# Gated delta-rule layer with a ternary feed-forward: first state and first output of every head copied by ScalarE, and a new hand-written order of stages

## Chip, cores and metric

One Trainium2 chip, all 8 cores. Each core computes one sequence of the batch of 8 by itself, with no traffic between cores. The metric is the device time in microseconds of the slowest core; lower is better.

## The reference, cut to what matters

The input is x of shape 8 x 512 x 256. A first layer projects it to q, k, v and z for 16 key heads (128 wide) and 32 value heads, so two value heads share one key head. q, k and v pass a causal convolution of 4 taps and a silu, q and k are normalized, and the gated delta rule runs over chunks of tokens:

```
T = inverse(eye - M)                      # M: strictly lower, k_beta k^T * decay, one for each chunk and head
v_prime = kcd_i @ state                   # kcd: T (k_beta exp g)
vn = v_i - v_prime
out = (q_i * exp(g_i)) @ state + attn @ vn
state = state * exp(g_last) + (k_i * exp(g_last - g_i))^T @ vn      # state is zero before the first chunk
```

The result is multiplied by silu(z), normalized for each head, and projected by W_out; then come a residual and a layer norm. The second part is a feed-forward of 1,024 hidden units with ternary weights (sign by a threshold at half the mean magnitude), again with residual and layer norm. For the first chunk of a head the state is zero: the new state is only the update, and the output is only attn @ vn. Those are the two plain copies of which the change speaks.

## The kernel before, in words

A core goes through 16 heads (a key head with its two value heads), each with 512 tokens in 4 chunks of 128, so 8 units of 128 x 128 a head. Three heads are under way at once: head s+1 or s+2 is projected and prepared, head s has its 8 triangular systems inverted, head s-1 runs the recurrence, and s-2 is projected by W_out and added.

Stages are functions for each engine, and a stage name such as `t_mm` or `conv` belongs to one engine's block. Their order is written out by hand in three lists, START (line 136, the first heads), ORDER (line 87, one steady head, with an offset for the head that each stage works on) and TAIL (line 196, the last heads and the feed-forward). `schedule` (line 290) joins them, and `steps` (line 308) lets every engine issue its own stages in that common order. So each list gives five queues, TensorE, ScalarE, VectorE, GpSimd and SyncE (which issues the DMAs), and each of them runs in order, with semaphore waits ahead of a stage. Nothing else decides what comes first.

What a head does, with the names of the stages and their lines:

- `load_raw` (565), `split_high` (VectorE, 1153, the cast at 1162) and `split_low` (GpSimd, 1383, at 1388) bring its weights as a rounded part and a rest. `project` (651, matmuls at 679) makes K, Q, V0, V1 in two PSUM banks in turn, `project_z` (683, at 701) z in two halves, in the same two banks. The projection of the next head's K waits for z's first half to be read, that of Q for its second.
- `tap` (ScalarE, 950, at 960) and three `conv` (VectorE, 1169, at 1174) are the convolution, `silu` (962) follows, `turn` (705) transposes, `squares` (977), `rnorm` (1395) and `spread` (721) normalize. `decay` (999, at 1005) takes the exponentials of three heads at once, in seven groups.
- `gram` (729) and `system` and `attn` (1189, 1195, at 1186) form the systems; `rounded`, `u_first` and `t_first` (1007, 1203, 1211) begin the inversion. Its six levels are each `p_mm` (750), `p` (the factor, VectorE, 1217, at 1222), `t_mm` (761), `u_mm` (767), `t_copy` and `u_copy` (ScalarE, 1012 and 1016). `resid_mm` (777), `resid` (1225), `fix_mm` (785), `fix` (1231) make one correction.
- For each chunk: `ks_mm` (793), `residual` (1237, at 1242 and 1248), `y` (808), `y_copy` (1020, at 1026), `update_mm` (821), `state` (1253), `qs_mm` (799), `q_part` (1028, at 1034), `intra_mm` (834), `out` (`output`, 1266).
- `gate`, `o_square`, `o_rnorm`, `o_norm`, then `o_turn` (838, at 847), `x_copy` (1045, at 1048), `x_low` (1279, at 1282), `out_mm` (850, at 860), `added` (1286). `load_wout`, `wo_split_high` and `wo_split_low` (line 1393) bring its weights.

Before the change `state` and `out` are VectorE's in all four chunks. In chunk 0 they copy a PSUM bank, [128, 256] fp32, to `st` and to `xo`:

```
nc.vector.tensor_copy(st[:, :, :].rearrange("p h d -> p (h d)"), upd_at).then_inc(st_ready.sem, 1)      # line 1258
nc.vector.tensor_copy(xo[:, 0, :, :].rearrange("p h d -> p (h d)"), qs_at).then_inc(o_ready.sem, 1)     # line 1273
```

`warm` (608) issues groups of matmuls on ones in the first stretch, whose result nobody reads. The feed-forward's weights are made ternary beside heads 3 to 11; `ff_abs` (line 1050) sums the magnitudes on ScalarE, in heads 3, 6 and 9, behind `u_copy(1)`.

Of the kernel before, what the change touches and what calls it, by code (L numbers as in the profile page):

```python
# [82 lines left out]
def at(offset, *stages):  # L83
# [4 lines left out]
    at(-1, ("intra_mm", 0), ("out", 0)) + at(0, ("p", 0), ("p_mm", 0)) + at(1, ("split_low", 1), ("silu", K), ("project", Q))  # L88
    + at(-1, ("ks_mm", 1)) + at(0, ("vt", 1), ("t_mm", 0)) + at(-2, ("x_low", g1)) + at(3, ("load_raw", 0))
    + at(0, ("u_mm", 0), ("turn", V0)) + at(-2, ("gate", g1)) + at(1, ("conv", K, 2)) + at(0, ("t_copy", 2))  # L90
    + at(-1, ("qs_mm", 1)) + at(0, ("u_copy", 2)) + at(-1, ("residual", 1)) + at(0, ("p_mm", 1)) + at(1, ("split_low", 2))
    + at(-1, ("y", 1)) + at(3, ("column", g1)) + at(1, ("conv", Q, 1)) + at(-1, ("y_copy", 2), ("o_square", g0))
    + at(2, ("split_high", 0)) + at(0, ("rnorm", Q), ("p", 1)) + at(-2, ("out_mm", g1)) + at(0, ("t_mm", 1), ("u_mm", 1))
    + at(-1, ("update_mm", 1)) + at(0, ("diagonal", g0), ("diagonal", g1)) + at(-1, ("intra_mm", 1), ("wo_split_high", 0))
    + at(0, ("p_mm", 2)) + at(1, ("conv", K, 3)) + at(-2, ("o_rnorm", g1)) + at(-1, ("state", 1)) + at(1, ("squares", K))
    + at(4, ("load_rows", 0)) + at(1, ("tap", V0)) + at(-2, ("o_norm", g1)) + at(0, ("turn", V1), ("p", 2), ("t_copy", 3))
    + at(-1, ("ks_mm", 2)) + at(0, ("kw", 0)) + at(-1, ("q_part", 2)) + at(1, ("key_tokens", 0)) + at(-1, ("out", 1))
    + at(0, ("t_mm", 2), ("u_mm", 2)) + at(-1, ("residual", 2), ("qs_mm", 2), ("y", 2)) + at(0, ("p_mm", 3))
    + at(1, ("turn", K), ("project", V0)) + at(3, ("mask_row", g0)) + at(-2, ("added", g1)) + at(1, ("conv", Q, 2))
    + at(0, ("u_copy", 3)) + at(-1, ("update_mm", 2)) + at(2, ("split_high", 1)) + at(1, ("tap", V1), ("conv", Q, 3))  # L100
    + at(0, ("p", 3)) + at(-1, ("state", 2)) + at(0, ("t_copy", 4)) + at(1, ("silu", Q), ("conv", V0, 1))
    + at(0, ("t_mm", 3), ("p", 4)) + at(-1, ("y_copy", 3), ("residual", 3)) + at(0, ("u_copy", 4)) + at(-1, ("x_copy", g0))
    + at(1, ("keys", 0), ("conv", V1, 1)) + at(-1, ("q_part", 3)) + at(0, ("low", g0)) + at(1, ("project", V1))
    + at(0, ("t_copy", 5), ("u_copy", 5)) + at(3, ("mask_row", g1)) + at(1, ("decay", 0)) + at(-1, ("out", 2))
    + at(0, ("p", 5), ("p_mm", 4), ("u_mm", 3)) + at(1, ("conv", V1, 2)) + at(-1, ("ks_mm", 3), ("x_low", g0))
    + at(1, ("conv", V0, 2), ("squares", Q)) + at(-1, ("o_square", g1)) + at(1, ("spread", 0)) + at(0, ("t_mm", 4))
    + at(1, ("rounded", g0)) + at(-1, ("intra_mm", 2), ("out", 3)) + at(2, ("split_high", 2)) + at(-1, ("y", 3))
    + at(1, ("conv", V0, 3)) + at(0, ("p_mm", 5)) + at(1, ("conv", V1, 3)) + at(-1, ("added", g0)) + at(1, ("z", g0))
    + at(0, ("u_mm", 4)) + at(-1, ("o_turn", g0)) + at(0, ("resid", g0)) + at(1, ("rounded", g1)) + at(-1, ("wo_split_low", 0))
    + at(4, ("column", g0)) + at(-1, ("qs_mm", 3)) + at(0, ("t_mm", 5), ("resid", g1)) + at(1, ("system", g0))  # L110
    + at(0, ("u_mm", 5)) + at(1, ("z", g1)) + at(0, ("y_copy", 0)) + at(-1, ("intra_mm", 3), ("out_mm", g0))
    + at(1, ("silu", V0)) + at(2, ("tap", K)) + at(1, ("attn", g0)) + at(0, ("resid_mm", g0), ("resid_mm", g1))
    + at(1, ("system", g1)) + at(0, ("fix", g0)) + at(1, ("turn", Q)) + at(0, ("fix", g1)) + at(1, ("gram", g0), ("gram", g1))
    + at(-1, ("x_copy", g1)) + at(0, ("fix_mm", g0), ("residual", 0)) + at(-1, ("gate", g0)) + at(1, ("silu", V1))
    + at(2, ("tap", Q)) + at(0, ("fix_mm", g1)) + at(1, ("t_copy", 0), ("rnorm", K)) + at(-1, ("o_rnorm", g0))
    + at(1, ("u_first", g0), ("project_z", g0), ("project_z", g1)) + at(-1, ("o_norm", g0)) + at(1, ("vt", 0))
    + at(0, ("y", 0)) + at(2, ("project", K)) + at(1, ("attn", g1)) + at(0, ("low", g1), ("q_part", 1))
    + at(1, ("t_first", g0)) + at(2, ("split_low", 0)) + at(1, ("u_first", g1), ("u_copy", 0), ("t_first", g1))
    + at(0, ("state", 0), ("y_copy", 1), ("update_mm", 0)) + at(2, ("conv", K, 1)) + at(1, ("t_copy", 1), ("u_copy", 1))
    + at(-1, ("o_turn", g1)) + at(0, ("load_wout", 0))  # L120
# [1414 lines left out]
```

## Time and profile before

| what | value |
| --- | --- |
| median of 3 runs | 574.66 us (572.99 to 576.14) |
| profiled execution's own time | 576.32 us |
| its span on the slowest core (core 1) | 574.5 us; cores 567.9 to 574.5 |
| TensorE / VectorE / ScalarE / GpSimd busy | 538.6 / 502.9 / 439.0 / 376.8 us |
| HBM traffic | 29.43 MB read, 0.59 MB written |

A span runs from a core's first instruction to its last; the execution's time has 1.8 us more around it. Busy time of TensorE (PE) is that of matmuls, each until its result has landed, so that rows of matmuls in a row overlap; PEld is its weight loads. DVE is VectorE, ACT ScalarE, POOL GpSimd. A bracket at the end of a timeline row gives the time for which the engine sat idle ahead of it and what released it.

### The profile page before, as it was taken

The numbers are of one execution on the slowest core, as the hardware profiler recorded it, in microseconds if no ns is written. First come the engines' busy times: TensorE is split into PE (matmuls) and PEld (weight loads), VectorE is DVE, ScalarE is ACT, GpSimd is POOL, SyncE is SP. The second block draws the span as 40 slices with busy tenths as digits, with TensorE's granted clock in tenths as the row PEclk, the third lists the DMA queues.
The fourth block names the chain that finished last, engine by engine and source line by source line (L and its number), as shares of the span: only waits on it lengthen the run. The fifth ranks groups of instructions, "written<-read, shape, count | busy, mean of one in ns | idle before, by whom it ended". The sixth has DMA issues, their size and how long they took to land.

```text
span 574.5 us, 15808 instructions; the slowest of 8 cores (567.9 to 574.5 us)
## 1 busy us (share of the span) xinstructions
PE 538.6 (94%) x5719; PEld 479.5 (83%) x5719; DVE 502.9 (88%) x1027; ACT 439.0 (76%) x1227; POOL 376.8 (66%) x448
## 2 busy tenths in 40 slices
PE   7697899999999999999999999999999999998996
PEld 5576788988898888889888979888888889887795
DVE  1897998998899999799999889999989898986675
ACT  3487789877879986968987787898787797866463
POOL 1128697687767769485867667685848482637574
PEclk9888899999999999999999999999999999999999
DMA  6115131411030222021113202020100000000001
GB/s 177 47 49 196 38 111 51 136 53 60 1 94 20 93 94 93 20 69 45 56 38 96 89 21 93 20 94 20 56 20 3 19 2 2 21 1 20 2 2 38
DMA packets 11324, 31.03 MB, mean 54 GB/s; under 512 B 1392, under 2 KB 4464, under 8 KB 11248
## 3 DMA queue, kind: packets, MB, share of 16 engines
q1 hardware_dynamic: 11104, 29.96, 16.0%
q8 instruction: 47, 0.77, 0.6%
q14 instruction: 29, 0.24, 0.2%
q10 hardware_dynamic: 144, 0.07, 0.0%
HBM read 29.43 MB, written 0.59 MB: 52 GB/s over the span
## 4 chain that ended last, share of the span: by engine, by line
PE 77%; ACT 9%; DVE 7%; issue 4%; DMA 2%; SPq 0%; POOLq 0%; POOL 0%; DVEq 0%; ACTq 0%
PE ps L679 14%; PE ps L860 7%; PE ps L701 7%; PE ps L834 5%; PE ps L808 5%; PE ps L718 5%; PE ps L739 4%; PE ps L750 4%; PE ps L821 4%; PE ps L793 4%; PE ps L761 3%; PE ps L767 3%; PE ps L799 3%; PE ps L891 2%; PE ps L777 2%
## 5 line engine op out<-in xcount | busy, mean ns | idle before, releaser
L1174 DVE SCALAR_TENSOR_TENSOR conv<-ps,par,conv 128x510 f32<-128x510 f32 (+2 forms) x192 | 140.6, 740 | 2.6 <-ACT conv L960 2.1
L679 PE MATMUL ps<-xb,wb 128*128 128x512 f32 x360 | 98.1, 407 | 0.1
L1222 DVE CAST_PREDICATED pl<-maskpar,ps 128x512 f16<-128x512 uint16 x96 | 67.4, 702 | 12.1 <-PE ps L750 11.1
L1014 ACT ACTIVATE t<-ps 128x512 f16<-128x512 f32 x96 | 57.9, 603 | 23.5 <-PE ps L761 22.0
L679 PEld LDWEIGHTS ps<-xb,wb 128*128 128x128 f32 x360 | 63.2, 189 | 11.2 <-issue 0.6
L1453 POOL TENSOR_TENSOR xo<-xo,zs 128x512 f32<-128x512 f32 (+1 forms) x34 | 41.9, 1233 | 34.5 <-DVE xo L1276 32.6
L1388 POOL TENSOR_TENSOR wb<-wraw,wb 128x512 fp32r<-128x512 f32 x45 | 57.1, 1280 | 8.3 <-DVE wb L1162 8.3
L1018 ACT ACTIVATE u<-ps 128x512 f16<-128x512 f32 x96 | 57.6, 600 | 3.5 <-PE ps L767 2.0
L960 ACT ACTIVATE conv<-ps,par 128x512 f32<-128x512 f32 x64 | 44.2, 692 | 20.3 <-PE ps L679 15.5
L860 PE MATMUL ps<-wo,xt 128*128 128x256 f32 x384 | 53.5, 287 | 0.0
L1393 POOL TENSOR_TENSOR wo<-wo_raw,wo 128x512 fp32r<-128x512 f32 x16 | 20.4, 1277 | 48.5 <-DVE wo L1167 48.5
L985 ACT ACTIVATE junk<-ps 128x128 bf16<-128x128 f32 x128 | 33.4, 279 | 22.9 <-PE ps L718 22.9
L701 PE MATMUL ps<-wb,xb 128*128 128x256 f32 x360 | 46.7, 286 | 1.9 <-ACT junk L985 1.9
L860 PEld LDWEIGHTS ps<-wo,xt 128*128 128x128 f32 x384 | 47.4, 189 | 0.7 <-DVE xt L1282 0.7
L834 PE MATMUL ps<-yb,attn 128*128 128x128 f32 x256 | 41.2, 284 | 6.4 <-ACT qe L1034 6.4
L701 PEld LDWEIGHTS ps<-wb,xb 128*128 128x128 f32 x360 | 44.0, 191 | 2.4 <-issue 2.4
L750 PEld LDWEIGHTS ps<-t,a 128*128 128x128 f16 x768 | 33.6, 98 | 13.3 <-ACT t L1014 6.9
L761 PEld LDWEIGHTS ps<-pl,u 128*128 128x128 f16 x768 | 30.9, 98 | 16.5 <-DVE pl L1222 12.0
L750 PE MATMUL ps<-t,a 128*128 128x64 f16 x768 | 38.7, 194 | 4.7 <-ACT t L1014 4.6
L761 PE MATMUL ps<-pl,u 128*128 128x64 f16 x768 | 38.9, 194 | 3.7 <-DVE pl L1222 3.7
L1041 ACT ACTIVATE ojunk<-xo 128x128 bf16<-128x128 f32 x128 | 38.0, 312 | 4.5 <-POOL xo L1453 4.5
L808 PE MATMUL ps<-res,u 128*128 128x128 f32 x256 | 40.4, 280 | 0.0
(166 smaller groups left out, 1560.9 us busy)
## 6 DMA issues: line engine op xcount, KB each, us to landing
wraw<-in_Wqkvz SPq DMA_DIRECT2D x15, 768.0 KB, 4.5
decays<-rows_scratch SPq DMA_DIRECT2D x15, 512.0 KB, 3.8
wo_raw<-in_W_out SPq DMA_DIRECT2D x16, 256.0 KB, 3.3
ff_raw<-in_WdownT SPq DMA_DIRECT2D x1, 1024.0 KB, 8.5
ff_raw<-in_WupT SPq DMA_DIRECT2D x1, 1024.0 KB, 4.9
ff_raw<-in_WgateT SPq DMA_DIRECT2D x1, 1024.0 KB, 4.8
wraw<-in_Wqkvz SPq DMA_DIRECT2D x3, 256.0 KB, 9.5
xo<-in_xT SPq DMA_DIRECT2D x1, 512.0 KB, 5.6
```

The costliest lines, as they stand in the source:

```text
L679: last = nc.tensor.matmul(proj_bank[c][:, :], wb[a % 2][:, pw, k, c * D:(c + 1) * D], xb[:, px, k * S:(k + 1) * S], start=(i == 0), stop=( ...
L701: last = nc.tensor.matmul(here, xb[:, px, tokens:tokens + C], wb[a % 2][:, pw, k, 4 * D:WCOL], start=(i == 0), stop=(i == len(PASSES) - 1))
L750: last = nc.tensor.matmul(packed_unit(p_bank, u), a16[:, u, :], half_unit(t16_, u, l, 0), start=True, stop=True)
L761: last = nc.tensor.matmul(packed_unit(t_bank, u), u16_[:, u, :], half_unit(pl[l], u, l, 0), start=True, stop=True)
L808: last = nc.tensor.matmul(ks_at[:, h * D:(h + 1) * D], u32[b % 2][:, unit(n, h), :], res[:, h, :], start=True, stop=True)
L834: last = nc.tensor.matmul(qs_at[:, h * D:(h + 1) * D], attn[b % 2][:, unit(n, h), :], yb[:, h, :], start=True, stop=True)
L860: last = nc.tensor.matmul(out_bank[:, i * H:(i + 1) * H], xt[:, px, unit(n, h), :], wo[:, pw, h, :], start=(j == 0), stop=(j == len(passes ...
L1014: nc.scalar.activation(halves(t16_, l, 0), packed(t_bank, l), ACT.Copy).then_inc(t_ready.sem, 1)
L1018: nc.scalar.activation(halves(u16_, l, 1), packed(u_bank, l), ACT.Copy).then_inc(u_ready.sem, 1)
L1174: nc.vector.scalar_tensor_tensor(out=conv[c][:, back:S], in0=proj_bank[c][:, 0:S - back], scalar=tap(c, back, a), in1=conv[c][:, back:S], ...
L1222: nc.vector.copy_predicated(halves(pl[l], l, 0), mask[:, None, :, :].broadcast_to([128, NU, C // (4 << l), 2 << l]), packed(p_bank, l)).th ...
L1388: nc.gpsimd.tensor_tensor(piece(wb[a % 2][:, 1], c), piece(wraw[a % 2], c), piece(wb[a % 2][:, 0], c), ALU.subtract)\
```

## The change

In the first chunk of every head, the copy of the update to `st` and that of the output to `xo` are ScalarE's, at the places that `state` and `out` of chunk 0 have in the order. VectorE's output of chunk 1 takes over the wait on the transposes of the head before. START, ORDER and TAIL are written anew; they hold the same stages. The code part in full:

```diff
@@ scalar
+            def first_state(b, n):
+                if n:
+                    return
+                act.wait_ge(upd_mm.sem, upd_mm.at(b, 1))
+                qs_mm.wait(act, b - 1, 3)
+                nc.scalar.activation(st[:, :, :].rearrange("p h d -> p (h d)"), upd_at, ACT.Copy).then_inc(st_ready.sem, 1)
+
+            def first_output(b, n):
+                if n:
+                    return
+                act.wait_ge(intra_mm.sem, intra_mm.at(b, 1))
+                if b == 0:
+                    act.wait_ge(z_mm.sem, 2)
+                    act.wait_ge(xs_low.sem, 1)
+                o_turn_mm.wait(act, b - 1, 2)
+                nc.scalar.activation(xo[:, 0, :, :].rearrange("p h d -> p (h d)"), qs_at, ACT.Copy).then_inc(o_ready.sem, 1)
@@ vector
             def state(b, n):
+                if n == 0:
+                    return
...
             def output(b, n):
+                if n == 0:
+                    return
                 ve.wait_ge(intra_mm.sem, intra_mm.at(b, n + 1))
+                ve.wait_ge(qe_ready.sem, qe_ready.at(b, n))
+                if n == 1:
                     o_turn_mm.wait(ve, b - 1, 2)
```

The order of a steady head, read out for each queue. Numbers in brackets are chunk, level, piece or half (K and Q are the first two channels), signs count heads from the one whose systems are inverted. Only what lies between two marks differs:

```
TensorE  before: t_mm(0) u_mm(0) turn(V0) | t_mm(1) u_mm(1) update_mm(-1,1) | update_mm(-1,2) t_mm(3) | y(-1,3) p_mm(5) u_mm(4)
TensorE  after:  t_mm(0) turn(V0) u_mm(0) | t_mm(1) update_mm(-1,1) u_mm(1) | t_mm(3) update_mm(-1,2) | u_mm(4) y(-1,3) p_mm(5)
TensorE  before: resid_mm(0) resid_mm(1) turn(+1,Q) gram(+1,0) gram(+1,1) fix_mm(0) fix_mm(1)
TensorE  after:  resid_mm(0) turn(+1,Q) resid_mm(1) gram(+1,0) fix_mm(0) gram(+1,1) fix_mm(1)
ScalarE  before: rounded(1) z(1) y_copy(0) silu(V0) tap(K) x_copy silu(V1) tap(Q) t_copy(0) vt(0) q_part(1) u_copy(0) y_copy(1) t_copy(1) u_copy(1) silu(K) vt(1)
ScalarE  after:  rounded(1) silu(V0) y_copy(0) tap(K) z(1) state(0) x_copy out(0) tap(Q) t_copy(0) vt(0) u_copy(0) y_copy(1) silu(V1) q_part(1) silu(K) t_copy(1) u_copy(1) vt(1)
ScalarE  before: t_copy(4) silu(Q) y_copy(3) u_copy(4) x_copy q_part(3) t_copy(5) u_copy(5)
ScalarE  after:  t_copy(4) silu(Q) u_copy(4) y_copy(3) x_copy q_part(3) u_copy(5) t_copy(5)
VectorE  before: state(0) conv(K,1) out(0) p(0) | residual(1) conv(Q,1) split(0) p(1) conv(K,3) | conv(Q,2) split(1) | added resid(0) resid(1) | fix(1) residual(0) u_first(0)
VectorE  after:  conv(K,1) p(0) | residual(1) conv(K,3) conv(Q,1) p(1) split(0) split(1) | conv(Q,2) | resid(0) added resid(1) system(0) residual(0)
GpSimd   before: wo_split_low column(0) gate(0) | split_low(0) split_low(1) gate(1) split_low(2) column(1) | mask_row(0) low(0) mask_row(1)
GpSimd   after:  column(0) wo_split_low gate(0) | column(1) split_low(0) gate(1) split_low(1) split_low(2) | mask_row(0) mask_row(1) low(0)
SyncE    before: load_raw load_rows load_wout
SyncE    after:  load_raw load_wout load_rows
```

In START, of what the steps below speak: VectorE's `p(0,4)` (the factor of level 4 of head 0) had `split_high(2,0)` behind it, and now has `split_high(1,2)`, `split_high(2,0)` and `residual(0,0)` ahead of it; `split_high(2,1)` no longer stands between head 1's two systems; `gram(1,1)` goes ahead of `fix_mm(0,0)`; `resid_mm(1,0)`, which was ahead of `intra_mm(0,3)`, now follows `out_mm(0,0)` and `turn(2,Q)`; `spread(1,0)` goes ahead of `t_mm(0,5)`; one group of `warm` moves from behind head 0's z to ahead of its `spread`, another between the two `g_first`. In TAIL `residual(15,0)` goes ahead of `p(15,5)`, `p_mm(15,0)` ahead of `intra_mm(14,0)`, and `ks_mm(14,1)` and `t_mm(15,0)` ahead of `qs_mm(14,1)`; the feed-forward's stages change places with a neighbour here and there.

## Rows read from the trace of the kernel before

**Rows 1.** The page: the span; busy time; the chain that ended last, by engine.
```profile
span 574.5 us, 15808 instructions; the slowest of 8 cores (567.9 to 574.5 us)
...
PE 538.6 (94%) x5719; PEld 479.5 (83%) x5719; DVE 502.9 (88%) x1027; ACT 439.0 (76%) x1227; POOL 376.8 (66%) x448
...
PE 77%; ACT 9%; DVE 7%; issue 4%; DMA 2%; SPq 0%; POOLq 0%; POOL 0%; DVEq 0%; ACTq 0%
```
**Rows 2.** The cores: span and mean granted clock of the slowest.
```profile
core 1: 574.5 us, clock 0.984
```
**Rows 3.** The chain in order of time, core 1: start, length, what.
```profile
358.61 1.42 PE ps L860 x12
...
390.47 1.44 PE ps L860 x12
...
421.36 1.42 PE ps L860 x12
```
**Rows 4.** The chain in order of time, 434 to 437 us.
```profile
434.28 0.49 ACT u L1018
...
434.81 0.04 ACT xt L1048
...
436.16 0.68 PE ps L834 x4
```
**Rows 5.** TensorE's waits, longest first: total, times, longest.
```profile
PE ps L834 <- ACT qe L1034: 6.4, 13, 0.5
```
**Rows 6.** Groups by line: a copy that moves; ScalarE's of that size.
```profile
L1258 DVE COPY st<-ps 128x256 f32<-128x256 f32 x16 | 6.7, 416 | 5.1 <-PE ps L821 5.1
L1026 ACT ACTIVATE yb<-ps 128x256 f32<-128x256 f32 x64 | 24.8, 388 | 4.1 <-PE ps L808 3.0
```
**Rows 7.** Timelines 442 to 449 us: ScalarE's K tap; TensorE's weight loads.
```profile
446.58 0.69 ACT L960 ACTIVATE conv<-ps,par 128x512 f32<-128x512 f32 x1 [0.44 <-PE ps L679]
447.91 1.23 PEld L679 LDWEIGHTS ps<-xb,wb 128*128 128x128 f32 x6
```
**Rows 8.** ScalarE's timeline one head earlier, 411 to 430 us.
```profile
418.82 0.69 ACT L960 ACTIVATE conv<-ps,par 128x512 f32<-128x512 f32 x1 [0.89 <-PE ps L679]
...
429.36 0.70 ACT L960 ACTIVATE conv<-ps,par 128x512 f32<-128x512 f32 x1
429.93 0.62 ACT L1014 ACTIVATE t<-ps 128x512 f16<-128x512 f32 x1
```
**Rows 9.** TensorE's timeline, 434 us: the transposes ahead of x_copy.
```profile
434.08 0.64 PE L847 MATMUL ps<-par,xo 128*128 128x128 f32 x4
```
**Rows 10.** VectorE's timeline in the start, 55 to 66 us.
```profile
55.40 0.69 DVE L1222 CAST_PREDICATED pl<-maskpar,ps 128x512 f16<-128x512 uint16 x1 [1.45 <-PE ps L750]
56.00 1.30 DVE L1162 CAST wb<-wraw 128x512 fp32r<-128x512 f32 x1
...
59.32 0.68 DVE L1222 CAST_PREDICATED pl<-maskpar,ps 128x512 f16<-128x512 uint16 x1
...
65.76 0.42 DVE L1162 CAST wb<-wraw 128x512 fp32r<-128x512 f32 x1
```
**Rows 11.** TensorE's timeline, 58 us: the product that factor 5 reads.
```profile
58.01 0.41 PE L750 MATMUL ps<-t,a 128*128 128x64 f16 x8 [0.79 <-ACT t L1014]
```
**Rows 12.** GpSimd's timeline, 56 us.
```profile
55.98 2.22 POOL L1429 TENSOR_TENSOR decays<-decays,rowv 128x512 f32<-128x512 f32 x2
```
**Rows 13.** The chain in order of time, 89 to 94 us.
```profile
89.82 0.50 ACT t L1014
...
91.50 0.50 PE ps L834 x4
...
93.41 0.46 PE ps L777 x8
```
**Rows 14.** The tail, 509 to 511 us: VectorE's and TensorE's timelines.
```profile
509.72 0.42 DVE L1273 COPY xo<-ps 128x256 f32<-128x256 f32 x1
...
510.29 0.67 PE L799 MATMUL ps<-st,kq 128*128 128x256 f32 x2 [0.37 <-DVE xo L1273]
```

More of the change, by code:

```diff
@@ L87 @@
 ORDER = (
[L88 to L117, printed above, removed]
@@ L118 @@
[L118 to L120 removed]
+    at(-2, ("intra_mm", 3), ("gate", g1)) + at(-1, ("resid", g0)) + at(-2, ("added", g0)) + at(-1, ("u_copy", 5))
+    + at(-2, ("out_mm", g0)) + at(-1, ("resid_mm", g0)) + at(1, ("split_low", 1)) + at(-1, ("t_copy", 5))
@@ new lines @@
+    + at(-1, ("residual", 3), ("q_part", 2)) + at(0, ("p_mm", 4)) + at(1, ("keys", 0), ("conv", V1, 1)) + at(0, ("u_mm", 3))
+    + at(-1, ("ks_mm", 3)) + at(0, ("low", g1)) + at(1, ("key_tokens", 0)) + at(0, ("u_copy", 3)) + at(-1, ("out", 2))
+    + at(1, ("tap", V1)) + at(0, ("t_copy", 4), ("p", 5)) + at(1, ("silu", Q)) + at(0, ("u_copy", 4)) + at(-1, ("y_copy", 3))
+    + at(1, ("spread", 0)) + at(-1, ("x_copy", g0)) + at(0, ("t_mm", 4)) + at(-1, ("q_part", 3)) + at(1, ("conv", V1, 2))
+    + at(-1, ("x_low", g0)) + at(1, ("conv", V0, 2)) + at(-1, ("intra_mm", 2)) + at(0, ("u_mm", 4)) + at(4, ("column", g1))
@@ L179 @@
-    ("column", 4, 1), ("split_high", 3, 1), ("p", 1, 3), ("gate", 0, 0), ("column", 0, 0), ("qs_mm", 0, 2), ("conv", 2, Q, 3),
-    ("update_mm", 0, 2), ("state", 0, 2), ("project", 2, V0), ("conv", 2, V0, 1), ("t_mm", 1, 3), ("t_copy", 1, 4),
-    ("silu", 2, Q), ("mask_row", 4, 0), ("u_copy", 1, 4), ("p", 1, 4), ("project", 2, V1), ("y_copy", 0, 3), ("x_copy", 0, 0),
-    ("residual", 0, 3), ("p_mm", 1, 4), ("u_mm", 1, 3), ("q_part", 0, 3), ("ks_mm", 0, 3), ("t_copy", 1, 5), ("u_copy", 1, 5),
@@ L188 @@
[L188 to L191 removed]
+    ("warm", 0), ("split_low", 0, 2), ("x_split",), ("load_raw", 1, 0), ("g_exp", 0), ("mask_row", 0, 0), ("split_low", 0, 0),
@@ new lines @@
+    ("t_mm", 1, 4), ("conv", 2, V0, 1), ("intra_mm", 0, 2), ("p", 1, 4), ("residual", 0, 3), ("o_norm", 0, 0), ("u_mm", 1, 4),
+    ("u_copy", 1, 3), ("keys", 2, 0), ("q_part", 0, 2), ("low", 1, 0), ("y", 0, 3), ("p_mm", 1, 5), ("out", 0, 2),
+    ("tap", 2, V1), ("o_turn", 0, 0), ("conv", 2, V1, 1), ("t_copy", 1, 4), ("p", 1, 5), ("silu", 2, Q), ("u_copy", 1, 4),
+    ("y_copy", 0, 3), ("x_copy", 0, 0), ("qs_mm", 0, 3), ("q_part", 0, 3), ("t_mm", 1, 5), ("split_high", 0, 1),
+    ("conv", 2, V1, 2), ("conv", 2, V0, 2), ("u_mm", 1, 5), ("intra_mm", 0, 3), ("x_low", 0, 0), ("out", 0, 3),
@@ new lines @@
+    ("vt", LAST - 1, 0), ("conv", LAST, K, 1), ("update_mm", 13, 0), ("residual", 13, 1), ("u_copy", LAST - 1, 0),
+    ("conv", LAST, K, 2), ("q_part", 13, 1), ("project", LAST, Q), ("turn", LAST - 1, V0), ("t_mm", LAST - 1, 0),
+    ("ks_mm", 13, 1), ("p", LAST - 1, 1), ("u_mm", LAST - 1, 0), ("qs_mm", 13, 1), ("y_copy", 13, 1), ("p_mm", LAST - 1, 1),
+    ("y", 13, 1), ("out_mm", 12, 1), ("t_mm", LAST - 1, 1), ("conv", LAST, K, 3), ("update_mm", 13, 1), ("state", 13, 1),
+    ("tap", LAST, Q), ("silu", LAST - 1, V1), ("o_norm", 12, 1), ("t_copy", LAST - 1, 1), ("silu", LAST, K), ("intra_mm", 13, 1),
```

333 lines of the change are left out of this document (173 added, 160 removed).

## The prediction

> **What bounds the kernel now.** I read the page first. TensorE is busy 94% of the span and carries 77% of the chain that ended last; ScalarE has 9% of that chain and VectorE 7% [rows 1]. So the copies that move, 13.3 us of VectorE time (32 at 0.416 us [rows 6]), count only where the chain leaves TensorE. Next the cores: they span 567.9 to 574.5 us [rows 1], and the slowest has a granted clock of 0.984 [rows 2].
>
> Then the chain in order of time, read by its period. The output product of a head's first half (L860) comes 30.9 or 31.9 us after that of the head before [rows 3]. The longer periods are those in which ScalarE has an extra job, the exponentials of three heads' decays with their table load or the absolute sum of a feed-forward weight. The rest of a period is TensorE, but for one place: from 434.28 to 436.16 the chain goes over ScalarE, u_copy, x_copy, q_part, and only then intra_mm (L834) starts [rows 4]. The list of waits gives 0.5 us for it, 13 times [rows 5], since a matmul's row goes on until its result has landed; by the chain it is 1.9 us a head. A steady head therefore consists of TensorE's own work and this one ScalarE step.
>
> **The change, part by part.** Per queue the two orders differ in a few places a head; I went through them against the timeline of the head that begins at 411 us and the next.
>
> *Copies.* Sixteen state copies and sixteen output copies of 0.416 us leave VectorE; ScalarE pays 0.388 us by its nearest row, yb, of the same size [rows 6], so 0.78 us a head. They come between the first tap of K and that of Q. ScalarE waited 0.44 us for the K tap [rows 7] and, in the head before, 0.89 us for the Q tap [rows 8]. Added there are the two copies and z of the second half, taken out a silu of about z's length: 0.8 us net, into 0.89 us of idle. It fits. The state's reader, ks_mm, comes behind the Q projection, the output's behind that, so no reader waits. Cost taken: nothing; cover: those 0.89 us. Bounds: 0 and, with the cover gone, 0.78 us a head.
>
> *z of the second half moves behind the K tap.* This adds a wait for TensorE: the projection of the next head's Q needs z's bank. z starts one step after the tap (446.58, and 0.57 from a tap to the next instruction, 429.36 to 429.93) and takes some 0.6 us, so it ends at 447.75; the weight load of that projection starts at 447.91 [rows 7, 8]. It is free by 0.16 us. Queued behind z on ScalarE are state, x_copy, output and the Q tap, and behind the projection all of TensorE. Taken at 0; this is the tightest new thing in the change.
>
> *Queue around the ScalarE step.* The new order puts u_mm(4) ahead of y(3), and u_copy(4) ahead of y_copy(3). But ScalarE has the same eight instructions between u_copy(3) and the end of q_part(3), and x_copy cannot start before o_turn has ended at 434.72 (434.08 + 0.64 [rows 9]); it started at 434.81 [rows 4]. So at most 0.1 us a head is won. Taken: 0; bounds 0 and -0.1 times 13, -1.3 us.
>
> *Feed-forward and decay heads.* silu(K) no longer stands between the absolute sum and t_copy(2), some 0.5 us less, but u_mm(1) goes behind update_mm, so the sum itself starts some 0.45 us later. Net 0. In decay heads the squares of Q, for which z waits, stand behind the same exponentials. 0. Turning Q earlier, resid and fix in between gram, and the residual of a head's first chunk ahead of its attention leave TensorE's total alone, and VectorE's results are ready before their products in either order: 0, covered by the gram products; with that cover gone one 0.7 us VectorE step a head. On GpSimd the column addition goes ahead of the weight's low part, and on SyncE load_wout and its DMA go ahead of load_rows; both queues have idle microseconds before the reader, 0.
>
> *Start.* Three places. (a) In head 0's inversion VectorE had factor 4 at 55.40, then a cast of 1.30 us and three convolution steps, so that factor 5 began at 59.32 [rows 10], though its product had ended at 58.42 (58.01 + 0.41 [rows 11]). The new order puts two casts and a residual ahead of factor 4, where VectorE had waited 1.45 us. Factor 5 could begin 0.9 us sooner. But a clear cast takes 0.42 us, and this one took 1.30 [rows 10], beside a GpSimd addition that began at 55.98 [rows 12]; if it is long again, factor 4 is late by 0.5 us. I take -0.5; bounds -0.9 and +0.5. The Trainium skill, SBUF — State Buffer, section "SBUF: two separate sides", says that VectorE and GpSimd share a port pair held as an exclusive lock, so that the loser blocks for the winner's whole instruction. By it the casts meet the next GpSimd addition too and this term is near +0.5; the long cast agrees. (b) The cast at 65.76 (0.42) between head 1's two systems [rows 10] moves away, and gram(1) goes ahead of fix_mm: -0.3, bounds -0.5 and 0. (c) Head 1's first resid_mm stands ahead of intra_mm in the old order, and both wait for t_copy (89.82 + 0.50 and its tail), while q_part is ready at 89.82. In the new order intra_mm and out_mm (91.50 to 93.41, 1.91 us) start at some 89.96, and resid_mm (0.46) follows, done at 92.33; in the old order the same three were done at 93.41 [rows 13]. -1.1, bounds -1.1 and -0.5.
>
> *Tail.* At head 14's first output VectorE is the path: its output copy runs from 509.72 to 510.14, and qs_mm starts at 510.29 [rows 14]. On ScalarE the state is there before, the output copy runs beside the factor, and ks_mm and t_mm go ahead of qs_mm. -0.4, bounds -0.8 and 0. In the last head the output copy has nothing beside it on either engine: 0.03 us. After that TensorE runs nearly back to back, and its sum is unchanged.
>
> *Clock.* One group of matmuls on ones moves forward, ahead of spread. It isn't on the path, but the slowest core's granted clock shows that the level isn't full everywhere [rows 2]. Taken at 0; bounds -3 and +3 us, about half of what that core spans over the fastest (6.6 us [rows 1]).
>
> **Sum.** -0.5 - 0.3 - 1.1 - 0.4 = -2.3 us. The profiled execution took 576.32 us for a span of 574.5; it is 1.66 above the median of the runs, 574.66. That makes 574.0 for such an execution, and 572.4 us against the median (-0.4%). About 0.5% (2.9 us) is what a measurement of this kernel can tell from no change.
>
> **The rivals.** *Nothing moves.* The start's gaps fill again, as each stage won meets the next late one (the decay's table load behind u_copy(5), GpSimd's diagonal), and steady heads are as they were. For: every period is unchanged by my reading, and what is left is short. About 574.5. *The ScalarE step shrinks.* u_copy ahead of y_copy lets q_part come 0.4 to 0.5 us sooner in each head, 13 times, some 6 us, beside the 2.3: 566.5 us. For: it is the one piece of every head that isn't TensorE's. Against: o_turn's end pins x_copy [rows 4, 9]. *Slower: z stands in the projection's way.* Place: the projection of Q; price: what z is late beyond 0.16 us. One instruction of 0.57 us ahead of it makes 0.4 us a head, 13 times, 5.2 us, less the 2.3: 577.5 us. It decides from the point where z ends later than 447.91 of that head. *Clock.* Another half-clock stretch falls on the slowest core, or one less: 569.5 or 575.5.
>
> **How the numbers follow.** Forecast 0.44; nothing moves 0.20; the ScalarE step shrinks 0.12; z in the way 0.12; clock 0.12, half on each side. Predicted is the likeliest, 572.4. The range leaves out most of the shrunken step's case and the outer part of z's: 568.8 to 577.2. Faster means under 571.8: the shrunken step, the lower clock side and nearly half of the forecast's own spread (its terms' bounds reach 3.3 + 1.3 below the median, 570.1): 0.12 + 0.06 + 0.20 = 0.38. Slower, over 577.5: most of z's case and a little of the clock's and of the terms' upper bounds: 0.11. Same: 0.51.
>
> **What would show it.** The period of L860 is still 30.9 and 31.9; L834 still waits some 0.5 us for q_part; no idle time before the Q projection's L679 (it would show as a wait on zs). Factor 5 of head 0 within 0.1 us of its product; resid of head 1 without a long wait for t_copy; no wait on xo near 510. VectorE's busy time down by 13 us, ScalarE's up by 12. I am wrong if the periods change by over 0.2 us in either direction, since there are thirteen of them and my terms all lie outside.

## The result, and the profile after

The changed kernel takes 576.65 us (median), the kernel before, timed beside it, 574.56. The ratio is 1.0034, with a 95% interval of 1.0024 to 1.0045: 0.3% slower, where 0.4% faster was forecast. The change is smaller than the 0.5% named in the prediction as what one can tell, but the interval leaves out both "no change" and the forecast. The profiled execution took 576.79 us.

The page of the kernel after (span; busy time of the engines; the chain by engine), to be held against [rows 1]:

```profile
span 575.0 us, 15808 instructions; the slowest of 8 cores (570.6 to 575.0 us)
...
PE 540.9 (94%) x5719; PEld 476.6 (83%) x5719; DVE 495.2 (86%) x995; ACT 448.0 (78%) x1259; POOL 376.7 (66%) x448
...
PE 77%; ACT 9%; DVE 7%; issue 4%; DMA 2%; POOL 1%; SPq 0%; POOLq 0%; ACTq 0%; DVEq 0%
```

The 32 copies have gone from VectorE to ScalarE (1,027 instructions less 32, 1,227 plus 32), and nothing else in these lines stands out. Matmul busy time overlaps itself, so the page can't show a cost of this size. The chain in order of time can. Kernel after, the marks that answer to [rows 3] (start, length, what; L864 is the old L860):

```profile
357.88 1.42 PE ps L864 x12
...
390.16 1.42 PE ps L864 x12
...
421.30 1.42 PE ps L864 x12
```

The periods are 32.28 and 31.14 us where they were 31.86 and 30.89. (The marks are the output products of a head's second half; the prediction calls them those of the first, which changes no period.) From the first mark of this kind to the thirteenth, twelve heads, the matmul records of every core give 380.0 us after and 376.7 before (all eight cores within 0.3 us in each kernel). From the end of the last of these products to the end of the span it is 89.4 us in both. So the repeated part has lost 3.3 us, and since the whole lost 2.1, the start of the slowest core has gained something. The wait that the prediction watched has not moved, against [rows 5]:

```profile
PE ps L838 <- ACT qe L1055: 6.4, 13, 0.5
```

Where the 3.3 us are: the chain of the kernel before, at two places of one head (updates of step 1; then the part behind the out product).

```profile
422.78 0.26 PE ps L761 x8
423.03 0.24 PE ps L767 x8
423.27 0.53 PE ps L821 x4
423.80 0.45 PE ps L834 x4
...
439.60 1.73 PE ps L739 x8
441.33 0.45 PE ps L785 x8
```

The same places in the chain of the kernel after (line numbers are four higher):

```profile
422.72 0.25 PE ps L765 x8
422.97 0.53 PE ps L825 x4
423.50 0.24 PE ps L771 x8
423.73 0.53 PE ps L838 x4
...
439.73 0.92 PE ps L743 x4
440.65 0.22 PE ps L789 x4
440.87 0.92 PE ps L743 x4
441.79 0.22 PE ps L789 x4
```

Nothing waits in either piece. t, u, p, resid and fix are fp16 products; update, intra, y, ks, qs, gram, project and the transposes are fp32. intra takes 0.45 us behind another fp32 group and 0.53 behind u; gram's two halves take 1.73 us together and 0.92 each with fix between them. The old order has a step from an fp16 group to an fp32 one 14 times a head, the new one 19 times: it put an fp32 group into five pairs that had stood together (t and u of level 0, t and u of level 1, u(4) and p(5), the two halves of resid, and fix into gram). Counted over the twelve heads, 227 such steps against 170; in the start 31 against 25; in the tail, without those beside the feed-forward's products, 27 against 26.

### The profile page after: what moved, and what is told of

Same layout as the page of the kernel before. It is cut to its first block, busy times and chain, and to the rows that moved or that the text cites. A ratio compares the mean times of both kernels' runs of the same rounds, so it can differ in the third digit from the quotient of the medians.

```text
span 575.0 us, 15808 instructions; the slowest of 8 cores (570.6 to 575.0 us)
## 1 busy us (share of the span) xinstructions
PE 540.9 (94%) x5719; PEld 476.6 (83%) x5719; DVE 495.2 (86%) x995; ACT 448.0 (78%) x1259; POOL 376.7 (66%) x448
## 4 chain that ended last, share of the span: by engine, by line
PE 77%; ACT 9%; DVE 7%; issue 4%; DMA 2%; POOL 1%; SPq 0%; POOLq 0%; ACTq 0%; DVEq 0%
PE ps L683 14%; PE ps L705 8%; PE ps L864 6%; PE ps L838 5%; PE ps L812 5%; PE ps L722 5%; PE ps L743 4%; PE ps L825 4%; PE ps L754 4%; PE ps L797 3%; PE ps L765 3%; PE ps L771 3%; PE ps L803 3%; PE ps L895 2%; PE ps L851 2%
## 5 line engine op out<-in xcount | busy, mean ns | idle before, releaser
L1243 DVE CAST_PREDICATED pl<-maskpar,ps 128x512 f16<-128x512 uint16 x96 | 67.7, 706 | 14.2 <-PE ps L754 12.4
L1404 POOL TENSOR_TENSOR wb<-wraw,wb 128x512 fp32r<-128x512 f32 x45 | 56.8, 1273 | 8.4 <-DVE wb L1183 8.4
L864 PE MATMUL ps<-wo,xt 128*128 128x256 f32 x384 | 53.7, 287 | 0.4 <-DVE xt L1298 0.2
L1409 POOL TENSOR_TENSOR wo<-wo_raw,wo 128x512 fp32r<-128x512 f32 x16 | 21.8, 1362 | 41.5 <-DVE wo L1188 41.5
L838 PE MATMUL ps<-yb,attn 128*128 128x128 f32 x256 | 42.5, 288 | 6.4 <-ACT qe L1055 6.4
L864 PEld LDWEIGHTS ps<-wo,xt 128*128 128x128 f32 x384 | 47.5, 188 | 1.0 <-DVE xt L1298 0.9
L765 PEld LDWEIGHTS ps<-pl,u 128*128 128x128 f16 x768 | 29.3, 97 | 20.2 <-DVE pl L1243 15.5
L812 PE MATMUL ps<-res,u 128*128 128x128 f32 x256 | 41.7, 285 | 0.0
```

The lines of the kernel that those rows point to most:

```text
L765: last = nc.tensor.matmul(packed_unit(t_bank, u), u16_[:, u, :], half_unit(pl[l], u, l, 0), start=True, stop=True)
L812: last = nc.tensor.matmul(ks_at[:, h * D:(h + 1) * D], u32[b % 2][:, unit(n, h), :], res[:, h, :], start=True, stop=True)
L838: last = nc.tensor.matmul(qs_at[:, h * D:(h + 1) * D], attn[b % 2][:, unit(n, h), :], yb[:, h, :], start=True, stop=True)
L864: last = nc.tensor.matmul(out_bank[:, i * H:(i + 1) * H], xt[:, px, unit(n, h), :], wo[:, pw, h, :], start=(j == 0), stop=(j == len(passes ...
L1243: nc.vector.copy_predicated(halves(pl[l], l, 0), mask[:, None, :, :].broadcast_to([128, NU, C // (4 << l), 2 << l]), packed(p_bank, l)).th ...
L1404: nc.gpsimd.tensor_tensor(piece(wb[a % 2][:, 1], c), piece(wraw[a % 2], c), piece(wb[a % 2][:, 0], c), ALU.subtract)\
```

## The experiments

The theory by then: **a step from fp16 to fp32 on TensorE costs 0.07 to 0.09 us, and the new order has more of them.** The rivals: the copies on ScalarE, or another queue, make the head longer. In all kernels the engines' queues could be given different orders, by one line that moves an event in one queue's list:

```diff
+SCHEDULES = {e: list(OWN) for e in ("PE", "ACT", "DVE", "POOL", "SP")}
+move(SCHEDULES["PE"], ("update_mm", 1), ("u_mm", 1, 1))   # update of head a goes behind u of head a + 1
```

**1. TensorE's queue as before, the rest as changed.**

```diff
+SCHEDULES["PE"] = OTHER        # START, ORDER and TAIL of the kernel before
```

> The changed kernel with one thing undone: TensorE's own queue has the order of the kernel before; ScalarE, VectorE, GpSimd and SyncE keep the new one, and the copies stay on ScalarE. THEORY (a switch on TensorE from an fp16 group to an fp32 group costs 0.07 to 0.09 us more than a group behind its own kind, and the new order has 285 of them where the old has 221): 64 switches fewer, at 0.075 us, so 4.8 us less than the changed kernel, 576.7 to 571.9, and the plain head's period back from 31.16 to 30.85 us. If the gain of the start comes from TensorE's order it goes as well, and the time is near 574.5 with the period at 30.85 all the same: the period decides. RIVAL (the two copies, or the order on ScalarE's or VectorE's queue, make the head longer): the period stays at 31.1 and the time at 576.6, or becomes worse as the queues no longer fit each other.

Measured: 580.27 us, ratio to the kernel before 1.0095 (1.008 to 1.0111). The theory missed by 8 us, and the rival's second clause, queues that no longer fit each other, came true. The table behind the experiments resolves it: TensorE's own part of the head came back as forecast (30.32 us), and idle time took its place, so that the period stayed at 31.05.

**2. The five splits put into the kernel before.**

```diff
+move(PE, ("update_mm", 1), ("t_mm", 1, 1))
+move(PE, ("u_mm", 4), ("y", -1, 3), False)
+move(PE, ("turn", Q), ("resid_mm", -1, g0), True, range(3, NK))
+move(PE, ("gram", g1), ("fix_mm", -1, g0))
+move(PE, ("turn", V0), ("t_mm", 0, 0))
```

> The kernel before, copies on VectorE, with five moves on TensorE's queue alone: the update between t and u of step 1, the turn of V0 between t and u of step 0, the last y between u of step 4 and p of step 5, turn Q between the two halves of resid (from the third head on), and the first fix between the two halves of gram. 284 switches from fp16 to fp32 in place of 221. THEORY (the switch is what costs): 63 times 0.075 us, 4.7 us more, 574.6 to 579.3 (578 to 580), the plain head's period from 30.85 to 31.2 us. RIVAL (ScalarE's copies or another queue): 574.6, the period 30.85, as neither is touched.

Measured: 579.25 us, ratio 1.0075 (1.0061 to 1.0089), period 31.12. The rival falls: the copies are VectorE's and no other queue is touched.

**3. The new order, copies back on VectorE.**

```diff
-def first_state / def first_output     (ScalarE)
+state and output of chunk 0            (VectorE, as before)
```

> The other half of the change: the new order on every queue, but the first state and the first output still copied by VectorE (in heads 13 and 15 the two copies stand later on VectorE's queue than the new lists have them, as it would wait for TensorE there otherwise). THEORY (TensorE's order): as slow as the changed kernel, 576.6 (575.8 to 577.6), the period 31.15 us; where VectorE comes late with it, more. RIVAL (ScalarE's copies cost the time): back at 574.5 or below, the period 30.85.

Measured: 585.78 us, ratio 1.0199 (1.0184 to 1.0214), 9 us above the changed kernel. That the copies on ScalarE cost time is refuted: in this order, copies on VectorE at those places cost 9 us. The clause on VectorE came true: TensorE waits for VectorE's t ahead of p, 0.25 us a head. Experiment 10 shows what holds that t up.

**4. The five pairs made whole in the changed kernel.**

```diff
+move(PE, ("update_mm", 1), ("u_mm", 1, 1))
+move(PE, ("u_mm", 4), ("p_mm", 0, 5))
+move(PE, ("turn", Q), ("resid_mm", -1, g1))
+move(PE, ("gram", g1), ("gram", 0, g0))
+move(PE, ("turn", V0), ("u_mm", 0, 0))
```

> The changed kernel with five moves on TensorE's queue alone, in every head: update behind t and u of step 1, u of step 4 behind p of step 5, turn Q behind both halves of resid, the second half of gram right behind the first, turn V0 behind t and u of step 0. 222 switches from fp16 to fp32 in place of 285. THEORY: 63 times 0.075 us less, 4.7 us, 576.7 to 572.0 (571.3 to 573.0), under the kernel before, since what the new order gains at the start stays; period 30.85 us. RIVAL (copies, or another queue): 576.6, period 31.15.

Measured: 579.89 us, ratio 1.0088 (1.0072 to 1.0103): a miss by 8 us. TensorE's own part fell as forecast, from 30.65 to 30.36 us a head, but the idle time ahead of the last intra rose from 0.49 to 0.73, and the hand-written tail went from 89.4 to 93.0 us, with new waits of 0.74 us for q_part and 0.70 us for VectorE's state. The chain of this kernel ahead of that intra, and its wait:

```profile
434.83 0.48 PE ps L866 x4
435.31 0.02 issue
...
435.36 0.08 ACT yb L1045
...
435.62 0.69 ACT xt L1084
436.31 0.52 ACT qe L1070 x2
...
436.97 0.68 PE ps L853 x4
```

```profile
PE ps L853 <- ACT qe L1070: 10.1, 14, 0.7
```

x_copy (xt) starts 0.31 us behind the end of o_turn (435.31), where it started at 434.81 behind 434.72 before [rows 4, 9]: ScalarE is still at y_copy (yb). In the new order u_copy(4) stands ahead of y_copy(3) on ScalarE's queue. That fits as long as TensorE makes u(4) ahead of y(3). With the pair u(4), p(5) whole, u(4) comes 0.7 us later, and y_copy, x_copy and q_part queue behind its copy. The change had altered both queues together, and undoing one alone made a new wait.

**5. The step measured by itself.**

```diff
+for _ in range(64):
+    for i in range(4): nc.tensor.matmul(s32[...128 columns], a32[:, i, :], m32[:, 0:128], start=True, stop=True)
+    for i in range(8): nc.tensor.matmul(s16[...64 columns], a16[:, i, :], m16[:, 0:64], start=True, stop=True)
```

> TensorE alone, on all eight cores, with no other engine beside it: it leaves out the whole computation and stores zeros. Stretches of matmuls, one line of code each: fp32 groups (4 matmuls of 128 columns) behind each other; fp16 groups (8 of 64 columns) behind each other; the two in turn; two of each in turn; fp16 groups of 4 with 128 columns, alone and in turn with the fp32 groups; fp32 groups of 2 with 256 columns, alone and in turn with the fp16 groups. THEORY (the kind of the group ahead decides): one fp32 group and one fp16 group in turn take 0.07 to 0.09 us more than the two take among their own kind, and two of each in turn take that once for four groups, not twice. RIVAL (what the new order cost came from waits or from PSUM banks in use by other engines, which this kernel does not have): the stretch in turn takes the sum of the two within 0.02 us.

The views of single lines, core 3 (shortest, median and longest record in ns; start of the first and of the last in us). An fp32 matmul stands as two records. L97 is fp32 alone, L99 fp16 alone, L101 the two in turn (64 groups of each), L104 two of each in turn (32 times), L109 and L111 the fp16 groups of 128 columns alone and in turn, L114 and L116 the fp32 groups of 256 columns alone and in turn.

```profile
L97 PEld LDWEIGHTS s<-m,a x512: 192/192/192, 119.5 to 176.6; 128*128 128x128 f32 x171
L97 PE MATMUL s<-m,a x512: 275/275/275, 119.7 to 176.7; 128*128 128x128 f32 x171
L99 PEld LDWEIGHTS s<-m,a x512: 98/98/100, 176.7 to 191.7; 128*128 128x128 f16 x171
L99 PE MATMUL s<-m,a x512: 192/193/193, 176.8 to 191.7; 128*128 128x64 f16 x171
L101 PE MATMUL s<-m,a x512: 275/275/356, 191.8 to 268.6; 128*128 128x128 f32 x171
L104 PE MATMUL s<-m,a x256: 275/275/356, 269.0 to 342.2; 128*128 128x128 f32 x128
L109 PE MATMUL s<-m,a x256: 219/219/220, 343.7 to 357.9; 128*128 128x128 f16 x128
L111 PE MATMUL s<-m,a x512: 275/275/328, 357.9 to 432.5; 128*128 128x128 f32 x171
L114 PE MATMUL s<-m,a x256: 379/379/435, 432.8 to 487.9; 128*128 128x256 f32 x128
L116 PE MATMUL s<-m,a x256: 379/379/463, 488.1 to 563.1; 128*128 128x256 f32 x128
L118 PE MATMUL s<-m,a x2: 275/316/356, 563.5 to 563.7; 128*128 128x128 f32 x2
```

From one line's first start to the next: fp32 group (176.8 - 119.7) / 64 = 0.892 us; fp16 group (191.8 - 176.8) / 64 = 0.234; in turn (269.0 - 191.8) / 64 = 1.206, so 0.080 us more than the two. Two of each in turn: (343.7 - 269.0) / 32 = 2.334, 0.082 more than twice the two, once for four groups. With 128 fp16 columns: 1.170 - 0.892 - 0.222 = 0.056. With 256 fp32 columns: 1.178 - 0.864 - 0.234 = 0.080. The theory holds: the step costs 0.08 us, with no other engine at work. By themselves these sums are for a step there and back; TensorE's timeline of the stretch in turn parts the two:

```profile
191.76 1.14 PE L101 MATMUL s<-m,a 128*128 128x128 f32 x8
192.73 0.40 PE L102 MATMUL s<-m,a 128*128 128x64 f16 x8
192.97 1.14 PE L101 MATMUL s<-m,a 128*128 128x128 f32 x8
```

From the first fp32 start to the first fp16 start it is 0.97 us (0.892 alone), from there to the next fp32 start 0.24 (0.234 alone). So the cost falls in the fp32 group behind an fp16 one, and the step back to fp16 costs nothing. One more reading lies in the longest record: 356 ns in the stretches in turn, 275 alone, 81 ns on an fp32 matmul, and 53 (328 - 275) behind 128-column fp16 products. Those take 26 ns more each than the 64-column ones (14.2 us / 256 = 55 ns against 15.0 us / 512 = 29), and the loss is 24 to 28 ns smaller. An fp32 weight load lasts 192 ns and an fp16 one 98 in these records; that the fp32 load is what sticks out behind a short last fp16 product fits all four numbers, but it is argued and not shown.

**6 to 8. The two costs mended together, and each alone.** The first adds one move on ScalarE's queue to the five of experiment 4; moves now act in ORDER alone, so that START and TAIL stay as the change has them (`skip=APART`).

```diff
+APART = {*START, *TAIL}
+... the five moves of experiment 4, each with skip=APART
+move(ACT, ("u_copy", 4), ("y_copy", -1, 3), skip=APART)
```

> The changed kernel with the five moves of e4_five_wholes on TensorE's queue, but in the repeated part of the order alone (start and tail stay as the change has them), and one move on ScalarE's queue: the copy of u of step 4 behind the last y copy, in place of ahead of it. THEORY (two costs: switches, 0.29 us a head; and, once they are gone, ScalarE's queue, where y copy, x copy and the scaled q part wait behind a u copy that comes later: the idle time ahead of the last intra is 0.73 us in e4 against 0.46 in the kernel before): TensorE's plain head is 30.35 us busy and 0.47 idle, the period 30.85, 3.3 us less than the changed kernel over twelve heads, start and tail as they are: 573.3 (572.6 to 574.2), 1.2 us under the kernel before. RIVAL (the new ScalarE load of two copies a head sets the wait): the idle time stays at 0.73, the time near 575.7.

Measured: 573.27 us, ratio to the kernel before 0.9984 (0.9971 to 0.9997): 3.4 us under the changed kernel and 1.3 under the kernel before, by an interval that just leaves out no change. Its chain and its wait:

```profile
419.61 1.42 PE ps L881 x12
...
450.46 1.42 PE ps L881 x12
```

```profile
PE ps L855 <- ACT qe L1072: 6.4, 13, 0.5
```

The period is 30.85 us and the wait is back at 6.4.

The same without the move on ScalarE:

```diff
-move(ACT, ("u_copy", 4), ("y_copy", -1, 3), skip=APART)
```

> As e6_wholes_and_y_copy without its move on ScalarE's queue: the five moves on TensorE's queue, in the repeated part alone. THEORY: the period 31.09 us as in e4, 0.05 under the changed kernel, as the idle time ahead of the last intra takes the place of the switches; tail 89.4 us and not the 93.0 of e4 (its moves in the hand-written tail made that): 576.7 less 0.9, 575.8 (575.2 to 576.5). RIVAL (the tail of e4 came from the repeated part): tail 93, time 579.

Measured: 576.25 us, ratio 1.0027 (1.0011 to 1.0043), period 31.09, idle 0.73, tail 89.4. And that move's opposite alone, in the kernel before (the copy of u(4) ahead of y_copy(3)):

```diff
+move(ACT, ("u_copy", 4), ("y_copy", -1, 3), False, skip=APART)
```

> The kernel before, copies on VectorE, TensorE's queue untouched, with one move on ScalarE's queue in the repeated part: the copy of u of step 4 ahead of the last y copy, as the new order has it. THEORY (that copy waits for a product which TensorE makes behind y and p, so y copy, x copy and q part all come later): the idle time ahead of the last intra from 0.46 to 0.73 us, the period from 30.8 to 31.1, over eleven or twelve heads 2.9 to 3.2 us: 577.6 (577.0 to 578.2). RIVAL (the idle time of e4 and e1 comes from the two copies on ScalarE, which this kernel does not have): 574.6, idle time 0.46.

Measured: 577.36 us, ratio 1.0056 (1.0034 to 1.0077), idle 0.70: the place on ScalarE's queue costs 0.24 us a head without any copy having moved.

**9. The new start alone.**

```diff
-OWN = schedule(ORDER, START, TAIL)
+OWN = schedule(ORDER, START_2, TAIL)     # START of the change in the kernel before
```

> The kernel before, copies on VectorE, its repeated order and its tail, with the new hand-written order of the start on every queue. 225 switches from fp16 to fp32 against 221, 0.3 us. THEORY (the start is the one part of the change that gains: e6 is 1.3 us under the kernel before with repeated part and tail as long as that one's): 573.3 (572.6 to 574.2), the mark of the first head's second out product some 1 us earlier in the median of the cores, TensorE's mean clock 0.994 to 0.996 as in the kernels with the new start (0.990 to 0.992 in those with the old one), the repeated part 376.7 us and the tail 89.4. RIVAL (that gain comes from the copies on ScalarE, or from the tail): 574.6, the clock 0.991.

Measured: 574.72 us, ratio 0.9998 (0.9981 to 1.0016): no gain, so this theory of the start falls as it stood. The clock rose as expected (0.994), the time did not follow. TensorE's timeline of this kernel (core 7) has a wait that experiment 6 lacks at that place:

```profile
67.30 0.41 PE L968 MATMUL ps<-pl,u 128*128 128x64 f16 x8 [1.26 <-DVE pl L1429]
```

A factor of head 1's inversion is late by 1.26 us. VectorE still has the two copies in that stretch, which is the one difference from experiment 6 there. Its timeline on the same core shows what the state copy does: VectorE stands still for the update that it copies, and a cast, an attn and the factor are queued behind it.

```profile
64.70 0.43 DVE L1465 COPY st<-ps 128x256 f32<-128x256 f32 x1 [1.14 <-PE ps L1028]
```

With the copies on VectorE the new start brings this wait with it.

**10. Copies back on VectorE in experiment 6's kernel.**

```diff
-def first_state / def first_output     (ScalarE)
+state and output of chunk 0            (VectorE, as before)
```

> The kernel e6_wholes_and_y_copy, the changed one with its two mends, but with first state and first output copied by VectorE again (in heads 13 and 15 they stand later on its queue, as in e3_order_only). THEORY (the new order leaves VectorE no room for them: in e3 TensorE waited 0.25 us a head for VectorE's t ahead of p): 5 to 9 us more than e6, 578 to 582, period 31.1 to 31.4. RIVAL (the copies are worth nothing, as the old order with them on VectorE has the same period as e6): 573.3.

Measured: 582.91 us, ratio 1.0142 (1.0122 to 1.0162), 9.6 us above experiment 6. Its list of waits has the reason, once a head:

```profile
PE ps L969 <- DVE t L1433: 3.2, 12, 0.3
```

VectorE's timeline, 420 us, shows why that t is late:

```profile
420.65 0.42 DVE L1477 COPY st<-ps 128x256 f32<-128x256 f32 x1 [1.25 <-PE ps L1040]
421.00 0.70 DVE L1433 STREAM_TRANSPOSE t<-u 128x512 f16<-128x512 f16 x1
```

The new order puts the state copy between the two halves of t_first (L1433); the old one has it behind both. On VectorE's queue the copy waits 1.25 us for TensorE's update, idle, and the second half of t, whose input is ready, waits with it. On ScalarE's queue it holds up no t: in experiment 6 the two halves run one behind the other. The p behind this wait takes 0.41 us of the chain in place of 0.24, as nothing overlaps it, so the wait costs some 0.4 us a head; a plain head lost 0.4 to 0.7, and the rest was not followed. Not tried: copies on VectorE in the new order, but behind both halves of t.

**11. ScalarE's move alone in the changed kernel.**

```diff
+move(ACT, ("u_copy", 4), ("y_copy", -1, 3), skip=APART)
```

> The changed kernel with TensorE's queue untouched and the one move on ScalarE's queue: the copy of u of step 4 behind the last y copy, in the repeated part. THEORY (TensorE makes that u ahead of y in the new order, so its copy never waits long: the place on ScalarE's queue costs only once TensorE's five pairs are whole): idle time ahead of the last intra stays at 0.49 us, period 31.15, 576.7 (576.0 to 577.3). RIVAL (ScalarE's queue is a cost of its own): 0.24 us a head less, 573.9.

Measured: 576.89 us, ratio 1.004 (1.0029 to 1.0051), idle 0.47. As forecast: that place is worth nothing while TensorE has u(4) early. The old order with the copies on ScalarE was not tried: there ScalarE's queue has copies that wait, by way of TensorE, for one of the two behind them.

All kernels in one table. Own time and idle time of a plain head are sums over TensorE's records, mean of two heads on three cores, idle being ahead of the last intra (in 3 and 10 with 0.25 ahead of p). Of the two heads of the kernel before, one has 0.13 us more in its `spread` than the other plain heads. "Start" is the slowest core's mean span over the executions less twelve heads and tail.

| kernel | time | own | idle | twelve heads | tail | start |
| --- | --- | --- | --- | --- | --- | --- |
| before | 574.56 | 30.36 | 0.46 | 376.7 | 89.4 | 106.7 |
| after | 576.65 | 30.65 | 0.49 | 380.0 | 89.4 | 105.3 |
| 1, TensorE's queue of before | 580.27 | 30.32 | 0.73 | 378.9 | 91.3 | 108.2 |
| 2, five splits in before | 579.25 | 30.71 | 0.47 | 380.9 | 89.4 | 107.0 |
| 3, new order, copies on VectorE | 585.78 | 30.90 | 0.74 | 385.6 | 91.4 | 107.2 |
| 4, five pairs whole | 579.89 | 30.36 | 0.73 | 379.1 | 93.0 | 105.9 |
| 6, whole and y_copy ahead | 573.27 | 30.35 | 0.50 | 376.6 | 89.4 | 105.4 |
| 7, whole, in ORDER | 576.25 | 30.34 | 0.73 | 379.1 | 89.4 | 105.5 |
| 8, u_copy(4) ahead, in before | 577.36 | 30.37 | 0.70 | 379.4 | 89.4 | 106.7 |
| 9, new start in before | 574.72 | 30.36 | 0.46 | 376.8 | 89.4 | 106.7 |
| 10, 6 with copies on VectorE | 582.91 | 30.67 | 0.75 | 383.1 | 91.3 | 106.6 |
| 11, y_copy ahead, in after | 576.89 | 30.68 | 0.47 | 380.1 | 89.4 | 105.5 |

## Why the prediction was wrong, step by step

**The step that failed** is this one: "Turning Q earlier, resid and fix in between gram [...] leave TensorE's total alone", and with it the sentence that a steady head "consists of TensorE's own work", taken as a fixed sum. The order of groups is part of that sum, and the forecast put it at nothing without a row. Five steps from fp16 to fp32 more a head cost 0.29 us by the table (30.65 against 30.36); against the other plain heads of the kernel before (30.26) it is 0.38, 0.077 each. Over all twelve heads TensorE's own time rose from 366.5 to 370.8 us (mean of the cores), 4.3 us for 57 steps or 0.075 each, and its waits fell from 10.3 to 9.2 us, in the heads with the decays and the feed-forward's sum, which the forecast had put at 0. Together that is the 3.3 us. Experiments 2 and 4 add and remove them, 5 measures the step alone, and 6 takes the loss away. The rows were in the chains: gram in one piece of 1.73 us, intra at 0.45 behind one group and 0.53 behind another. I had costed an instruction by its row and not by what stands ahead of it. (The 1.73, and both values of intra, stand in the chain of the kernel before; gram cut in two was only seen after.) The prediction's own test caught it: periods changed by over 0.2 us. That 576.65 still lies inside the stated range is no credit to the mechanism: the range was wide enough for the rivals.

**The ScalarE step** came out at 0, as taken, and the reason given (o_turn's end pins x_copy) holds in the kernel after: x_copy starts 0.08 us behind it (434.85 and 434.93 by the chain). It holds only because TensorE makes u(4) early; experiment 8 shows 0.24 us a head for ScalarE's new place by itself. The rival that this step shrinks never came.

**The copies** cost nothing, as taken: with the step's loss mended and the copies on ScalarE (experiment 6), twelve heads take 376.6 us against 376.7 before, so they gain nothing there either. The forecast called VectorE's steps ready in either order, and with the copies on ScalarE they are. Experiments 3 and 10 show that the new order with the copies left on VectorE costs 9 to 10 us more, so the two halves of the change can't be judged apart. What counts is less the 0.4 us of a copy than its place: on VectorE it waits for the update ahead of t. VectorE's busy time fell by 7.7 us and not by 13. The sum of its rows fell by 9.7: the 32 rows of `u_first` took 0.57 us each in place of 0.47, 3.3 us together, for a reason not looked for. Busy time counts overlapping rows once, which makes the rest.

**z of the second half.** The rival's wait exists, but once, in the start, not 13 times. TensorE's timeline of the kernel after:

```profile
41.81 0.98 PE L683 MATMUL ps<-xb,wb 128*128 128x512 f32 x3 [0.76 <-ACT zs L978]
```

**The start** was forecast at -1.9 us and measured -1.4 (105.3 against 106.7). Two of its three terms can be read. (a) Factor 5's product waited 1.47 us for it before and 0.39 after, with 0.26 us of issue time new behind it, -0.8 for the -0.5 forecast; VectorE's two casts there took 0.75 us together, from 48.59. The lock on the port pair, by which this term would have been near +0.5 (the Trainium skill, SBUF — State Buffer, section "SBUF: two separate sides"), was not put to the test: GpSimd's next addition of that size began at 49.86 (core 3), behind the casts, where the forecast had them meet. (c) Resid's wait of 1.36 us is gone and 0.43 and 0.22 have come, -0.7 for -1.1. TensorE's timelines, before (core 5):

```profile
54.67 0.41 PE L761 MATMUL ps<-pl,u 128*128 128x64 f16 x8 [1.47 <-DVE pl L1222]
```

```profile
84.30 0.22 PE L777 MATMUL ps<-t,a 128*128 128x128 f16 x1 [1.36 <-ACT t L1014]
```

and after (core 3):

```profile
54.01 0.41 PE L765 MATMUL ps<-pl,u 128*128 128x64 f16 x8 [0.39 <-DVE pl L1243]
```

```profile
82.91 0.68 PE L838 MATMUL ps<-yb,attn 128*128 128x128 f32 x4 [0.43 <-ACT qe L1055]
83.80 0.98 PE L864 MATMUL ps<-wo,xt 128*128 128x256 f32 x6 [0.22 <-DVE xt L1298]
```

Against them stand the 0.76 us for z and six steps more to fp32 (0.4 to 0.5 us). (b), gram ahead of fix, I could not tell from the rest.

These waits are not what the slowest core's start gained. Both terms, and most of the new steps, lie between head 0's second t product and its second out product, with which the start ends; z's wait lies ahead of it. The window sums of that stretch, in the kernel before (core 0) and after (core 7); the second number is its length, the third from the right the granted clock:

```profile
43.73:100.58 56.85, 51.65 (x585) 44.95 (x585) 51.93 (x94) 49.93 (x125) 47.12 (x55) 1.00 0.31 99
```

```profile
47.20:103.73 56.53, 52.84 (x585) 45.49 (x585) 50.06 (x92) 50.83 (x127) 49.35 (x59) 1.00 0.32 104
```

At a granted clock of 1.00 this stretch takes 56.8 to 56.9 us before (four cores) and 56.5 to 56.8 after (all eight): what is won and lost there comes to some -0.4. The other four cores of the kernel before had 0.94 to 0.97 there and took 57.9 to 59.1 us. The rest of the start has no gain at equal clock: over the executions compared, cores with a mean clock of 0.991 to 0.993 need 103.4 us for the start before and 104.9 after (each core's span less twelve heads and tail). But the mean granted clock is 0.9945 after and 0.991 before (the slowest core of the profile before had 0.984 [rows 2]), and over these executions a core's span is 0.4 us shorter for each 0.001. So what the slowest core gained is the clock's, a term taken at 0 with bounds of 3 us, and not the waits'. That the sum of the start came near the forecast is luck. In experiment 9 the clock rose as well (0.994), and the wait behind VectorE's state copy took it back.

**The tail** was forecast at -0.4 and came out at 0. The wait of qs for head 14's output [rows 14] is gone, but a factor is late by 0.84 us where q_part was by 0.49 before, and in the last head the output copy on ScalarE costs 0.33 us in place of 0.17. Kernel after:

```profile
499.04 0.41 PE L765 MATMUL ps<-pl,u 128*128 128x64 f16 x8 [0.84 <-DVE pl L1243]
```

The sum, then: start -1.4, repeated part +3.3, tail 0, in all +1.9 for +2.1 measured. Open are why gram takes 1.79 us and not 1.73 in experiments 4 and 6, what sets the clock in the start, and why an fp16 group makes the next fp32 group longer.

## What to carry to other kernels

Where a bound engine runs back to back, cost an edit by the length that each group has in the chain behind its new neighbour, not by its own row; count the steps from a short fp16 group to an fp32 one, and keep such groups in pairs. A list of queues that was changed together has to be undone together: look, for each event moved on one queue, for the copy on another that now comes before its input. And a copy that waits makes everything behind it in its queue wait: given to another engine it takes that wait along, so look at what stood behind it, and not only at its own 0.4 us. Before a gain is put down to an order, compare cores at the same granted clock.

## What the runs showed of the hardware

A step from fp16 to fp32 matmuls costs 0.08 us behind 64-column fp16 products, whether the fp32 products have 128 or 256 columns, and 0.056 us behind 128-column fp16 ones (fp32 of 128 columns); the way back costs nothing (0.24 us from the first fp16 start to the next fp32 start in turn, 0.234 alone). The Trainium skill, TensorE: Matmul & The Clock Gate, section "Back-to-back issue gap", says that the spacing of matmuls is set by load and product together and gives some 81 ns for 128 columns. Experiment 5 shows neither: fp16 matmuls of 128 columns, each with its load, came every 55 ns here, those of 64 columns every 29 ns, so the spacing went with the columns, though a load's own record is 98 ns. The same page of the Trainium skill, section "Weight-path perf modes — Fast Weight Load (FWL) and DoubleRow", says that the fast load is for types other than fp32; the records agree, with 98 ns for fp16 and 192 for fp32.
